# Gated cross-attention block: the second pair's normalise and turn moved within the first slot, and the last copy of turned probabilities put ahead of the residual add in slots without projections

**Trace summary.** One profiled execution on the slowest core, in us unless ns is written; L12 is line 12 of the kernel. 1 busy time (PEld: TensorE's weight loads), 2 busy tenths in 40 slices (PEclk: granted clock), 3 DMA queues, 4 the chain that ended last, 5 costly groups with the idle time before them and its releaser, 6 DMA issues.

```text
span 463.6 us, 13744 instructions
## 1 busy us (share of the span) xinstructions
PE 448.9 (97%) x4519; PEld 416.1 (90%) x4519; DVE 349.7 (75%) x1682; ACT 335.5 (72%) x1281; POOL 179.4 (39%) x189
## 2 busy tenths in 40 slices
PE   8779999999999999999999999999999998899997
PEld 8678999999999999999998999889999998789897
DVE  4868787878787878787878898977879879545541
ACT  4568777777777878787877777677777778655432
POOL 3254444434343434343425343333335445413310
PEclk9989999999999999999999999999999999999999
DMA  6910000000000000000000000000000000001012
GB/s 207 267 46 13 1 14 4 11 0 11 0 11 0 11 0 11 0 11 0 11 3 1 13 2 13 1 14 1 1 2 2 2 1 3 1 1 46 24 47 68
DMA packets 14987, 10.21 MB, mean 22 GB/s; under 512 B 2176, under 2 KB 13072, under 8 KB 14944
## 3 DMA queue, kind: packets, MB, share of 16 engines
q1 hardware_dynamic: 13712, 8.48, 6.4%
q10 hardware_dynamic: 1232, 1.18, 0.8%
HBM read 7.56 MB, written 2.10 MB: 21 GB/s over the span
## 4 chain that ended last, share of the span: by engine, by line
PE 90%; DVE 2%; ACT 1%; issue 0%; DVEq 0%
PE A L841 14%; PE T L853 13%; PE O L883 12%; PE O L871 12%; PE A L779 10%; PE A L781 10%; PE A L780 10%; PE T L1053 6%; PE A L788 1%; PE O L1023 1%; ACT prob L337 1%; DVE v L474 1%; DVE probT L513 0%; DVE wabs L629 0%; DVE Wt L650 0%
## 5 line engine op out<-in xcount | busy, mean ns | idle before, releaser
L243 POOL TENSOR_TENSOR prob<-prob,invsum 128x512 f32<-128x512 f32 x128 | 133.6, 1048 | 227.3 <-DVE invsum L507 227.2
L337 ACT ACTIVATE prob<-prob,rowmin 128x128 f32<-128x128 f32 x512 | 198.1, 393 | 0.0
L499 DVE CUSTOM_DVE_ANT_0 prob<-A,bias 128x128 f32<-128x128 f32 x512 | 112.9, 286 | 17.4 <-PE A L841 13.7
L337 ACT ACTIVATION_READ_ACCUMULATOR prob<-prob,rowmin 128x1 f32 x512 | 99.0, 193 | 0.0
L346 ACT ACTIVATE probT<-T 128x512 f32<-128x512 f32 x64 | 37.7, 589 | 82.5 <-PE T L853 82.5
L841 PE MATMUL A<-qk 64*128 64x128 f32 x1024 | 67.6, 283 | 6.1 <-DVE v L474 3.5
L841 PEld LDWEIGHTS A<-qk 64*128 64x128 f32 x1024 | 61.3, 191 | 12.0 <-issue 12.0
L853 PE MATMUL T<-ident,prob 128*128 128x128 f32 x512 | 68.5, 277 | 0.0
L871 PE MATMUL O<-probT,v 128*64 128x128 f32 x1024 | 63.0, 276 | 3.3 <-DVE probT L513 3.3
L331 ACT ACTIVATE qk<-A 128x512 f32<-128x512 f32 x120 | 64.8, 587 | 1.8 <-PE A L781 1.1
L871 PEld LDWEIGHTS O<-probT,v 128*64 128x64 f32 x1024 | 55.3, 137 | 11.6 <-issue 11.6
(11 more groups left out here) (175 smaller groups left out, 742.3 us busy)
## 6 DMA issues: line engine op xcount, KB each, us to landing
C<-in_ctx SPq DMA_DIRECT2D x16, 128.0 KB, 2.1
out<-X SPq DMA_DIRECT2D x7, 256.0 KB, 2.3
Wo_sb<-in_L_xattn_Wo SPq DMA_DIRECT2D x1, 512.0 KB, 10.6
maskb<-in_mask_BxS_bf SPq DMA_DIRECT2D x1, 448.0 KB, 11.5
prob<-in_L_xattn_Wk SPq DMA_DIRECT2D x1, 256.0 KB, 3.7
prob<-in_L_xattn_Wk ACTq DMA_DIRECT2D x1, 256.0 KB, 4.2
prob<-in_L_xattn_Wq SPq DMA_DIRECT2D x1, 256.0 KB, 5.9
prob<-in_L_xattn_Wq ACTq DMA_DIRECT2D x1, 256.0 KB, 6.1
```

Source lines behind the costliest of these rows:

```text
L243: pool.tensor_tensor(pr, pr, invsum[:, c % 2, 4 * g:4 * g + 4].unsqueeze(2) .to_broadcast([P, 4, P]), ALU.mult).then_inc(prob_done, 1)
L337: e = act.activation(prob[:, c % 2, h, :], prob[:, c % 2, h, :], ACT.Exp, bias=rowmin[:, c % 2, h:h + 1], scale=-1.0, accum_out=rowsum[:, ...
L499: m = dve.tensor_tensor_reduce(prob[:, c % 2, h, :], A[g][:, n * P:n * P + P], bias[:, c % 2, :], 1.0, FMAX, ALU.add, ALU.min, rowmin[:, c ...
```

**Timings so far.**

| | us |
|---|---|
| median of 3 runs | 465.65 (465.26 to 466.68) |
| the profiled execution, its own time | 465.45 |
| its span in the profile | 463.6 |
| PE busy | 448.9 (97%) |
| DVE busy | 349.7 (75%) |
| ACT busy | 335.5 (72%) |
| POOL busy | 179.4 (39%) |

**Computes.**

```python
def attention(q, ctx, Wq, Wk, Wv, Wo, bo, mask):       # q = layernorm(x)
    qh, kh, vh = (split_heads(t) for t in (q @ Wq, ctx @ Wk, ctx @ Wv))
    dots = jnp.einsum('bhid,bhjd->bhij', qh, kh) * SCALE
    dots = jnp.where(mask[:, None, None, :], mask_value, dots)
    dots = jnp.where(causal[None, None, :, :], mask_value, dots)
    attn = jax.nn.softmax(dots, axis=-1)
    return merge_heads(jnp.einsum('bhij,bhjd->bhid', attn, vh)) @ Wo + bo

x = x + jnp.tanh(g_xattn[0]) * attention(layernorm(x), ctx, Wq, Wk, Wv, Wo, bo, mask)
x = x + jnp.tanh(g_ffn[0]) * ffn(layernorm(x))         # quantised weights + LoRA, gelu between
```

**Patch.** In the start, DVE no longer normalises the second pair between the copies of the first q and k; it does so in the first slot, after the first group of scores is masked. PE turns that pair after two of the four value projections, and ACT and DVE split it later in the slot. The value copies are shared out anew: ACT takes 0 and 2, DVE 1 and 3, and the fourth projection goes to bank T0 in place of O0, once ACT has read the first out of it. In the first slot DVE takes the reciprocals of the third group after the copy of job 5 and not before it. In slots without jobs DVE copies the fourth group of turned probabilities before it adds y.

```diff
-        FIRST_V_BANKS = (T0, T1, O1, O0)
+        FIRST_V_BANKS = (T0, T1, O1, T0)
         TURN_1 = O0
 # ACT, slot
                 if there(i, c):
                     exps(i, c, 0)
                 if first:
-                    first_v_copy(1)
+                    first_v_copy(0)
+                    turn_hi(0, 1, TURN_1)
                 if there(i, c):
                     exps(i, c, 1)
                 if first:
-                    first_v_copy(3)
+                    first_v_copy(2)
 # ACT, before the first slot
-            turn_hi(0, 1, TURN_1)
             for c in range(LEAD):
                 slot(0, c)
 # DVE, slot
                     mask_max(i, c, 0)
                     if first:
-                        turn_lo(0, 1, TURN_1)
+                        pair_norm(0, 1)
                     mask_max(i, c, 1)
-                if first:
-                    first_v_copy(0)
                 if there(i, c - 1):
                     inverse(i, c - 1, 3)
                 if there(i, c - 1):
                     probT_copy(i, c - 1, 1)
                 if there(i, c):
                     mask_max(i, c, 2)
+                    if first:
+                        first_v_copy(1)
+                        turn_lo(0, 1, TURN_1)
                     mask_max(i, c, 3)
                 if there(i, c + 1):
                     batch_bias(i, c + 1)
                 if first:
-                    first_v_copy(2)
+                    first_v_copy(3)
...
-                if there(i, c - 2):
+                if there(i, c - 2) and jobs:
                     add_y(i, c - 2)
                 if there(i, c - 1):
                     probT_copy(i, c - 1, 3)
+                if there(i, c - 2) and not jobs:
+                    add_y(i, c - 2)
...
-                if there(i, c):
+                if there(i, c) and not first:
                     inverse(i, c, 2)
                 if jobs:
                     job(i, c, 5)
+                if first:
+                    inverse(i, c, 2)
 # DVE, before the first slot
             first_qk_copy(1)
-            pair_norm(0, 1)
             first_qk_copy(3)
 # PE, slot
                 if isinstance(i, int) and 4 * i + c == 0:
-                    turn(0, 1, TURN_1)
                     for w in range(4):
                         if w < 2:
                             pe.wait_ge(wv_lo, w + 1)
+                        if w == 2:
+                            turn(0, 1, TURN_1)
                         if w == 3:
-                            pe.wait_ge(tlo_done, 2)
+                            pe.wait_ge(v0_act, 1)
                         project_v(0, 0, w, FIRST_V_BANKS[w])
                 if isinstance(i, int) and 4 * i + c == 1:
                     pe.wait_ge(v0_act, 2)
+                    pe.wait_ge(tlo_done, 2)
```

**Estimate beforehand.** PE was taken to bound the kernel, so only its waits could give time back: 465.65 - 4.7 (start) - 1.6 (last slots) = 459.4 us, put at 459.8 for small new waits, range 457.8 to 462.6.

**Effect.** Run time went down by 1.1%.

| | before | after |
|---|---|---|
| median, us | 466.16 (465.26 to 467.94) | 461.33 (460.56 to 461.78) |
| ratio, 95% interval | | 0.989 (0.9856 to 0.9924) |
| profiled execution, us | 465.45 | 460.56 |
| its span, us | 463.6 | 458.8 |
| PE busy | 448.9 (97%) | 448.1 (98%) |

The kernel is 4.8 us faster (466.16 - 461.33), and the two profiled spans differ by the same 4.8 us. The forecast was 459.8 us in a range of 457.8 to 462.6, so the measured time is 1.5 us above it and inside the range.

A forecast was written before the change was run, and what follows sets the result against it.

The forecast's parts named there:

- the start: From the first copies to the scores of batch 1: 3.3 us earlier plus 1.4 us of clock, together 4.7 us.
- the tail: Last three attention slots: DVE's copy of turned probabilities starts before the add, saving about 0.4, 0.6 and 0.6 us, 1.6 together.
- The normalise held the first copies of q and k: Start: with the normalise moved, DVE's copy starts near 12.0, not 14.34, and batch 0's scores near 12.8, about 2.4 us earlier.
- The reciprocal held the copy of job 5: First slot's end: the copy starts near 23.3, not 26.62, and batch 1's scores near 24.1, not 27.4: 3.3 us.
- The clock: Scores of batch 1, 3.6 us at clock 0.54: a shorter PE wait before them returns most of the loss, 1.4 us.
- the first 2.4 us: Earlier start of batch 0's scores, contained in the 3.3 us at the first slot's end, where it would otherwise be swallowed.
- The strongest way to no gain: First slot: late second-pair split or fourth value projection costs PE 4 to 5 us; time 466.0; chance of same 0.03.

**Why the prediction was right, and which of its terms was not.**

The main cause of the 4.8 us is that TensorE stops waiting in the first slot, and with the waits keeps its clock: the scores of batch 2, where the pipeline becomes TensorE-bound, start at 36.1 and not at 40.4 us, which is 4.3 of the 4.8 us. The last slots give 0.55 us. The forecast's sum was a gain of 6.3 us, of which it held back 0.4: the start fell short of it by 0.4 and the tail by 1.05 us. The time came out inside the range because the start, the larger term, was nearly right.

**The normalise held the first copies of q and k.** It was said that the copy behind it would start near 12.0 and the scores of batch 0 near 12.8 us; they started at 11.9 and 12.75. Right. With the normalise alone put back, the scores of batch 0 waited 2.53 us again and everything from batch 1 on came 3.2 us later.

**The reciprocal held the copy of job 5,** the last value copy of the first slot, which the scores of batch 1 wait for. It was said that without its wait for ACT's exponentials the copy would start near 23.3 and the scores of batch 1 near 24.1 us; they started at 23.87 and 24.71. Right in kind and 0.6 us late, of which 0.3 is the later start of the whole profile (ACT's first copy at 10.54 and not at 10.26). With the reciprocal alone put back, the scores of batch 2 came 3.2 us later than in the kernel with the start's changes and as late a first copy; with it alone moved, 2.4 us of the 4.3 appeared.

**The clock.** It was said that most of the slow scores' loss, 1.4 us, would go with the wait. In the kernel before, TensorE waited 2.41 us ahead of the scores of batch 1 and these took 3.60 us at a granted clock of 0.54, close to the lower of its two levels (0.5, 1.2 GHz; 1.00 is 2.4 GHz). After the change the wait is 0.88 us and they take 2.06 us at 1.00, which is 1.5 us back. With only the reciprocal moved a wait of 1.35 us left the clock up, and with only the reciprocal put back a wait of 2.41 us brought it down to 0.56. So in these profiles the fall followed the wait and not the place in the program. The Trainium skill says this too ("TensorE: Matmul & The Clock Gate", Part 1: how busy the engine has been recently sets its clock, and idleness brings it down); these four profiles agree, though the length of one wait alone does not decide it, as the last section shows. The timed executions carry the point further than the one profile of each kernel: the mean granted clock was 0.993 in 19 of 27 executions of the kernel before, against 0.996 in its profile with one such fall, and 1.000 in all four of the changed kernel. So the change gives back more clock in a typical execution than the two profiles show.

**The sum of the start** was 4.7 us and measured 4.3: the scores of batch 1 started 2.7 us earlier (3.3 was said) and took 1.5 us less (1.4). The two moves do not add. The reciprocal alone won 2.4 us at the scores of batch 2. The normalise, added to it, won 3.2 us where the first copy of q and k came early (10.6 us; of this 1.1 was a fall of the clock in the run with it put back). Where the first copy came late (12 us), it and what moved with it won only 0.9 us: 37.92 against 37.04 us. The prediction was right that the first 2.4 us would otherwise be swallowed at the slot's end: with a late first copy and the reciprocal not moved, the other moves left the scores of batch 2 where they had been (40.27 and 40.32 us). In time on one chip, though, with the tail's new order in both kernels, these moves were worth 1.8 us (463.49 against 465.33). The mean granted clock points to why: it was 0.996 in all five timed executions with them and 0.993 in six of ten without. Where the second loss of clock lies in those six was not profiled; the run with the normalise put back shows one way, a fall at the scores of batch 0.

**The tail is the term that was mis-sized**: 0.4 + 0.6 + 0.6 = 1.6 us was said for the three slots without jobs; 0.0 + 0.15 + 0.4 = 0.55 us was measured, and the tail's change alone gives 0.54 us in its profile. The step that failed was to take DVE's copy for the only wait of the attend (the product of turned probabilities and values). Two more things stand behind it: ACT's copy, and the add itself, which the change only moved behind the copy and for which PE's attend waits too. ACT's copy of turned probabilities stands behind eight exponentials and ended just ahead of DVE's. This could be read in the timeline of the kernel before, in ACT's row beside DVE's:

```profile
386.16 0.57 ACT L346 ACTIVATE probT<-T 128x512 f32<-128x512 f32 x1
...
386.07 0.68 DVE L513 COPY probT<-T 128x512 f32<-128x512 f32 x1
```

They end within 0.02 us of each other (386.73 and 386.75). The page named DVE because it was last. In the second slot ACT ended 0.3 us before DVE. In the third, which has no exponentials of a next batch, the add waits for its product, and the attend starts 0.21 us after the add's end: 0.54 of the 1.07 us stay. Moving ACT's copy ahead of half of the exponentials brought the first two waits down to 0.85 and 0.54 us, which shows that ACT's copy was the last to end. Both attends then start 0.22 and 0.21 us after the end of the add, so the add comes next. A wait for bank O1, which another split still read, then took most of the 0.7 us back. So 0.7 of the missing 1.05 us is ACT's copy (0.32 + 0.37). Another 0.2 us is what the add behind the copy still costs: with ACT's copy moved too, the three waits fell by 1.4 us in all and not by 1.6. The last 0.13 us is that the second attend took 2.10 and not 1.97 us.

**The strongest way to no gain** that was named, a new wait for the second pair's split or the fourth value projection, came up small: 0.27 and 0.29 us, with the clock at 1.00.

**What to carry to other kernels.**

A wait that the profile puts down to one engine has a second one behind it. Before its length is counted as gain, read when each of the other awaited semaphores was set, in every instance: here another engine's was set 0.02 and 0.3 us before the last in two of three. And where an instruction is moved behind the one that is waited for, look whether somebody waits for it as well; here PE waited for both. In a program-ordered engine, an instruction that waits for a slow producer should stand behind the ones that somebody else is waiting for: one reciprocal of 0.18 us, moved behind a copy, was worth 2.4 us. Where a wait of some microseconds on TensorE is followed by slow matmuls, taking it away pays twice. Compare the mean granted clock of all timed executions with the profile's before you take the profile for typical.

**What the runs showed of the hardware.**

**The normalise was slow while POOL was at work.** Its two instructions took 2.52 us among the first copies and 0.60 us after the first masking. In the kernel before, POOL's rows and DVE's run side by side, and each normalise ends just behind one of POOL's two splits:

```profile
11.83 2.50 POOL L266 TENSOR_TENSOR Wv_lo<-probT,Wv_hi 128x512 fp32r<-128x512 f32 x2
```

```profile
13.11 1.30 DVE L461 TENSOR_SCALAR xn<-X,meanvar,rstd 128x128 f32<-128x128 f32 x1
```

After the change the bias took that place: 1.11 us in place of 0.28, beside the same split, and the first masking started at 14.99 us. The copies out of PSUM were not slowed (0.68 us beside the split and away from it). The Trainium skill gives a reason in "SBUF — State Buffer" (section "SBUF: two separate sides"): DVE and GpSimd contend for one pair of ports, which the one that comes first holds for its whole instruction, and the other waits; on DVE's side this concerns instructions in a two-port mode or with two inputs in SBUF. The trace agrees in time for the bias, which has two inputs, and for the normalise (1.30 us against 0.34 for one instruction away from the split); whether the normalise runs in that mode no run shows.

```profile
12.11 2.51 POOL L266 TENSOR_TENSOR Wv_lo<-probT,Wv_hi 128x512 fp32r<-128x512 f32 x2
...
13.66 1.11 DVE L485 SCALAR_TENSOR_TENSOR bias<-maskb,causal 128x128 f32<-128x128 uint8 x1
```

No run took the split away, but in the profile with only the tail's order changed it began later, at 13.02 us, 0.31 us behind the normalise. There the first of the normalise's two instructions took 0.34 us and the second, beside the split, 1.43 us. So the slowness came with the split and not with the place in the program.

**Equal waits do not always bring the clock down.** After 2.54 us without a matmul the scores of batch 0 ran at 1.00 in the kernel before and took 2.36 us; with the normalise put back into the changed kernel, 2.53 us at the same place brought the clock to 0.66 over the next 5 us, and they took 3.36 us. So about 1 us of a kernel with such a wait can come and go between profiles.

**The start moved by up to 2.0 us between executions, more by TensorE's pace than by the weights.** In eight profiles of kernels that issue the same transfers ACT's first copy started between 10.13 and 12.12 us. ACT's split of Wk, which waits for the weights, began between 4.91 and 5.85 us, which is at most 0.9 us of it. The rest is how fast the first projections ran. The same instructions in two profiles, in the run with the normalise put back and in the one with only the tail changed:

```profile
6.40 0.28 PE L950 MATMUL A<-tT_lo,Wk_hi 128*128 128x256 f32 x1
7.34 0.72 PE L950 MATMUL A<-tT_hi,Wk_lo 128*128 128x256 f32 x4
```

```profile
6.39 0.42 PE L947 MATMUL A<-tT_lo,Wk_hi 128*128 128x256 f32 x1
8.17 1.20 PE L947 MATMUL A<-tT_hi,Wk_lo 128*128 128x256 f32 x4
```

They stand at the same time at first, and yet ACT's first copy starts at 10.60 in the one and at 11.82 us in the other. In all four late profiles these matmuls followed each other every 0.21 us and took 0.41 us each until 10.2 to 10.8 us, and then every 0.12 us and 0.28 each; in the early ones the fast pace was there by 7.2 us at the latest. That is close to the ratio of the two clock levels. The column of the granted clock prints 1.00 in both, so the pace is read from the durations and not from it.

With the normalise in its old place the scores of batch 0 started between 15.13 and 15.51 us all the same: the normalise ended beside POOL's split, and DVE's next copy started at 14.31 to 14.68 us in all four such profiles. With it moved they started at 12.43 to 14.38 us, and followed the first copy.
